# Where the tensor engine loads the expert numbers of a routed feed-forward stage

## The diff under test

All 24 words are loaded into 24 registers after the transposes of the first two pairs and ahead of the wait on `w_split`; a pair then takes its expert numbers from the register of its word by the same shift and mask as before. Nothing else is changed.

```diff
-        experts, word = {}, {}
+        experts, words = {}, []
+
+        def load_words():
+            for at in range(NTILE // PACK):
+                words.append(pe.value_load(tile_expert[0:1, at:at + 1], min_val=0, max_val=E ** PACK - 1))
 
         def hidden_slots(i):
             if i == 0:
                 pe.wait_ge(w_split, E)
-            if 2 * i % PACK == 0:
-                at = 2 * i // PACK
-                word[0] = pe.value_load(tile_expert[0:1, at:at + 1], min_val=0, max_val=E ** PACK - 1)
-            experts[i] = [(word[0] >> (4 * ((2 * i + j) % PACK))) & (E - 1) for j in range(2)]
+            experts[i] = [(words[2 * i // PACK] >> (4 * ((2 * i + j) % PACK))) & (E - 1) for j in range(2)]
             pe.wait_ge(xs_split, i + 1)
...
         turn_slots(0)
         turn_slots(1)
+        load_words()
         hidden_slots(0)
         for i in range(NPR):
```

## The computation

```python
probs = jax.nn.softmax(xt @ w_router, axis=-1)
top_w, top_i = jax.lax.top_k(probs, TOP_K)                  # TOP_K = 4 of E = 16
top_w = top_w / jnp.sum(top_w, axis=-1, keepdims=True)
cw = jnp.zeros((T, E), xt.dtype).at[jnp.arange(T)[:, None], top_i].add(top_w)
g = jax.nn.silu(jnp.einsum('td,edh->teh', xt, we1)) * jnp.einsum('td,edh->teh', xt, we3)
g = g * cw[:, :, None]
moe_out = jnp.einsum('teh,ehd->td', g, we2)
shared = jax.nn.silu(xt @ ws1) * (xt @ ws3) @ ws2
out = shared / (k + 1) + moe_out * (k / (k + 1))
```

## Baseline

| what | value |
|---|---|
| median of three runs | 1416.11 us |
| profiled execution, own time | 1413.97 us |
| its span in the trace | 1412.2 us |
| TensorE busy over the span | 1259.2 us (89%) |
| VectorE, ScalarE, GpSimd busy | 62%, 43%, 38% |
| first and last routed pair's first product at | 983.07 us, 1218.93 us |

### One profiled run, no edit

The page is one execution under the profiler, slowest core; times in us unless marked ns, Lnnn a source line. Parts: engine busy times, 40 slices in busy tenths (PEclk is TensorE's granted clock), DMA queues, the critical chain, the costliest instruction groups (busy, mean ns, idle before and its releaser), DMA issues. The chain is left out here.

```text
span 1412.2 us, 22716 instructions
## 1 busy us (share of the span) xinstructions
PE 1259.2 (89%) x6756; PEld 808.6 (57%) x6756; DVE 879.3 (62%) x2312; ACT 611.8 (43%) x1061; POOL 534.5 (38%) x993
## 2 busy tenths in 40 slices
PE   5527999999999999999999999893898999999985
PEld 4424454444544544544544544442887888888874
DVE  7675666666666666666666666535545444478875
ACT  3203444444343444444443443344556555445441
POOL 0010544544534444445445344552000000177775
PEclk9857999999999999999999999995999999999997
DMA  6616345344354353453443443565445455346673
GB/s 218 211 25 161 86 106 124 90 115 111 96 121 102 94 125 97 104 127 89 112 117 91 120 105 87 160 207 181 146 160 168 158 167 162 119 151 232 211 239 100
DMA packets 155782, 190.55 MB, mean 135 GB/s; under 512 B 50193, under 2 KB 111121, under 8 KB 154641
## 3 DMA queue, kind: packets, MB, share of 16 engines
q1 hardware_dynamic: 142608, 153.44, 39.5%
q0 software_dynamic: 13056, 35.67, 7.8%
HBM read 73.43 MB, written 56.62 MB: 92 GB/s over the span
## 5 line engine op out<-in xcount | busy, mean ns | idle before, releaser
L936 ACT ACTIVATE probs<-ps_s 128x512 f32<-128x512 f32 (+7 forms) x512 | 308.6, 648 | 404.3 <-PE ps_s L839 366.7
L856 PE MATMUL ps_o<-probs,v_ones 128*64 128x512 f32 (+3 forms) x1536 | 333.4, 513 | 6.0 <-POOL probs L718 5.8
L985 DVE CUSTOM_DVE_ANT_0 masked_part<-ps_x,mask 128x384 bf16<-128x384 f32 (+2 forms) x442 | 219.2, 498 | 150.4 <-PE ps_x L815 141.7
L718 POOL TENSOR_SCALAR_AFFINE_SELECT probs<-probs 128x128 f32<-128x128 f32 x512 | 147.8, 293 | 405.4 <-ACT probs L936 400.5
L815 PE MATMUL ps_x<-stack 96*128 96x512 f32 (+1 forms) x632 | 239.3, 398 | 17.9 <-DVE o_b L1016 13.0
L1203 POOL DMA_INDIRECT picked<-slot_results,rows x128 | 133.1, 1040 | 306.7 <-DMA slot_results<-ys 263.6
L815 PEld LDWEIGHTS ps_x<-stack 96*128 96x128 f32 x632 | 115.0, 190 | 233.6 <-DVE part_max L985 139.1
L839 PE MATMUL ps_s<-stack 97*128 97x512 f32 (+3 forms) x768 | 236.8, 372 | 5.2 <-issue 2.2
L839 PEld LDWEIGHTS ps_s<-stack 97*128 97x128 f32 x768 | 132.2, 193 | 57.6 <-issue 20.6
L988 DVE TENSOR_REDUCE part_max<-ps_x 128x1 f32<-128x512 f32 x190 | 131.1, 690 | 51.0 <-PE ps_x L815 51.0
L747 POOL DMA_INDIRECT slot_tokens<-token,token_rows x128 | 129.5, 1011 | 49.1 <-issue 48.7
(11 more groups left out here) (192 smaller groups left out, 2135.2 us busy)
## 6 DMA issues: line engine op xcount, KB each, us to landing
stack<-qk_hi SPq DMA_DIRECT2D x256, 128.0 KB
xs<-slot_tokens SPq DMA_DIRECT2D x72, 256.0 KB, 2.8
slot_results<-ys SPq DMA_DIRECT2D x72, 256.0 KB, 2.0
stack<-qk_lo SPq DMA_DIRECT2D x128, 128.0 KB
xT<-turned SPq DMA_DIRECT2D x8, 1024.0 KB, 5.4
tokens_turned<-xT SPq DMA_DIRECT2D x32, 256.0 KB, 2.7
xg<-tokens_turned SPq DMA_DIRECT2D x8, 1024.0 KB
x_in<-in_L_attn_x SPq DMA_DIRECT2D x8, 512.0 KB, 5.3
```

Source lines behind the costliest of these rows:

```text
L718: pool.affine_select(out=probs[:, at, c * P:(c + 1) * P], in_=probs[:, at, c * P:(c + 1) * P], compare_op=ALU.is_ge, fill=0.0, base=0, pat ...
L856: last = nc.tensor.matmul(ps_o[h * 64:(h + 1) * 64, q0:q1], v_ones[:, p, c, :], probs[:, (2 * c + h) % NP, q0:q1], start=(c == 0), stop=(c ...
L936: nc.scalar.activation(probs[:, s % NP, c * P:S], ps_s[h][:, c * P:S], ACT.Exp, scale=SCALE).then_inc(exped, 1)
L985: nc.vector.tensor_tensor_reduce(masked_part[:, m % 4, 0:width], part, mask[:, GRP - width:GRP], 1.0, -3e38, ALU.add, ALU.max, out).then_i ...
```

## Forecast, written ahead of the run

The prediction took TensorE to set the pace through the 72 routed pairs. It summed 11.5 us gained from the gaps and 3.5 us given back at the start to 8 us faster, 1408.0 us, range 1404.0 to 1411.5 us.

## Timing with the edit

Run time went down by 0.78%.

| | before | after |
|---|---|---|
| median | 1416.40 us (1414.44 to 1417.15, 4 runs) | 1405.16 us (1403.16 to 1407.07, 4 runs) |
| profiled execution, own time | 1413.97 us | 1405.63 us |
| its span | 1412.2 us | 1403.9 us |

The ratio after to before is 0.9922, with a 95% interval of 0.9905 to 0.9939: 11.2 us faster by the medians, 8.6 to 13.5 us by the interval.

A forecast was written before the change was run, and what follows sets the result against it.

The forecast's parts named there:

- TensorE bounds the pairs, so the gaps are worth their full length.: In the 72 routed pairs TensorE sets the pace, waiting for other engines only 5.5 us in all.
- the strongest counter-case: In the pairs, ScalarE's and VectorE's chain sets the pace, gaps return as VectorE waits: 1419.5 us; chance of slower 0.03.
- 23 gaps of 0.5 us, 11.5 us in all.: Ahead of every third pair's first product TensorE idles 0.5 us for a word load; removing 23 gains 11.5 us.
- The 24 loads in a row outlast the wait by 3.5 us.: Before the first product, 24 loads at 0.6 us take 14.4 us against 11.1 us idle; first product 3.5 us later.
- What follows the pairs shifts with them.: After the 72 pairs, the shared expert and GpSimd's gathering start from the pairs' end and shift with it.
- The sum of 8 us, 1408.0 us.: Whole kernel: 11.5 us gained in the pairs, 3.5 us given back at the start, 8 us faster, so 1408 us.

## Looking back

### Why the prediction was right in direction and 3 us short in size

The main cause of the measured gain is that 23 register loads left TensorE's instruction stream inside the stage whose pace TensorE sets. The pairs took 240.73 us before and 227.92 us after, 12.81 us less, and nothing behind them changed length (188.40 and 188.51 us). Three kernels bear it out: with a load ahead of every pair, 48 more, the kernel took 1445.75 us against 1416.1 us; with half of the words left in place it took 1410.01 us; and with the loads only shifted to another place among the products it took 1414.62 us, nearly the time before.

- *TensorE bounds the pairs, so the gaps are worth their full length.* Right. After the change its waits for VectorE ahead of the pairs' output products are 6.2 us against 5.5 us, and those ahead of the hidden transposes, which the prediction left out, 1.1 us against 1.0 us. So the other engines took back 0.8 us; the strongest counter-case, that the gaps would come back as such waits and the time rise to 1419.5 us, did not happen.
- *23 gaps of 0.5 us, 11.5 us in all.* This is the term that was mis-sized. The row of waits counts the idle time alone, and matrix products overlap where no load stands between them. From the first product of one pair to that of the next it was 3.58 us with a load and 2.93 us without: 0.65 us a load, 15.0 us in all, less the 0.8 us that the other engines took back. The pairs gained 12.81 us, and 1.46 us more went because in the changed kernel's trace the granted clock fell to 0.50 behind a stall: 14.27 us without that, 0.62 us a load. A kernel with the same pairs, the loads only moved ahead of the first transposes, kept a clock of 1.00 in that stall and gained 14.30 us in its pairs. The 48 added loads cost 0.58 us each in their trace and 0.62 us each by the medians, the 11 loads taken away in the half-way kernel 0.58 us each; of the 48, some 4.4 us went into waits for VectorE, which shrank from 5.5 to 1.1 us.
- *The 24 loads in a row outlast the wait by 3.5 us.* Right: they took 0.65 us each instead of the 0.6 us put down, 15.7 us in all, and the first product came 3.74 us later behind the last attention product. That it is the length of the row that costs was shown with 12 words ahead: 7.9 us of loads, and no delay (24.28 against 24.20 us).
- *What follows the pairs shifts with them.* Right, to 0.1 us.
- *The sum of 8 us, 1408.0 us.* The two profiled executions differ by 8.3 us, which looks like a hit and partly is one by chance: 12.81 us gained in the pairs, already less the 1.46 us of the clock that the sum did not have, 3.74 us lost at the start, and 0.77 us lost outside the change's reach. The medians differ by 11.2 us, with 8.6 to 13.5 us by the interval; 1405.16 us lies in the range of 1404.0 to 1411.5 us, 2.8 us under the point. With 0.62 us a load the sum is 23 x 0.62 - 3.7 = 10.6 us. The remaining 0.6 us is inside the spread of the runs, and I can't assign it.

Open stays why loading ahead of the transposes took 1407.78 us in the median, though from the last attention product on it was 2.4 us shorter than the changed kernel in its profile. Its attention stage ended 6.1 us later, with granted clocks down to 0.56 in 940 to 950 us. The attention stage is the same code in all kernels, and one and the same kernel varies as much: this one's five runs lie between 1403.43 us (mean granted clock 0.957) and 1410.38 us (0.953), and one run of the kernel before took 1428.18 us at 0.908 where its median is 1416.12 us. So it is likely chance, but no run tells that apart from an effect of the order.

### What to carry to other kernels

On an engine that sets the pace, count the sequencer's own work (register loads, assertions) as path, and look for it as idle time "issue"; a load moved among the products keeps its cost, and one moved into a wait loses it. Measure how long that wait is from where the engine's program for the stage really begins, and put there only as many loads as fit: here 12 cost nothing and 24 overran by 3.7 us. Price a gap by the period of the loop with and without it (0.65 us here), not by the idle row alone (0.51 us).

### What the runs showed of the hardware

- A register load from SBUF on TensorE's sequencer takes 0.30 us, with the register operation and assertion 0.65 us from one load to the next in a row, and a pair was 0.65 us longer with one than without (3.58 against 2.93 us); behind queued products the load alone took 0.50 us in the median.
- TensorE's sequencer did not run far ahead: the load behind twelve products started 0.3 us ahead of the last product's start.
- TensorE's idle time at the change of program block was only partly usable: a load with nothing to wait for, put first in the new block, started at 974.2 us, 8.5 us behind the last product of the old block. ScalarE's first instruction of the new block stood at 974.10 us too, some 3.3 us behind the issue of the old block's last store.
- The products behind the same stall took 1.46 us more in one trace than in another, as the granted clock was 0.50 instead of 1.00 in 1082 to 1084 us, though the waits were nearly as long (1.03 and 0.69 us, against 1.03 and 0.58 us); and the end of attention, the same code in every kernel, lay between 958.87 and 965.67 us in the profiles, latest where the clock fell to 0.56 in a stretch of it. One run of the kernel before took 1428.18 us at a mean granted clock of 0.908, against a median of 1416.12 us. Differences of a few us are best read between two fixed instructions of the same stage.
